# Quantising the last LayerNorm's rows from the residual sum in PSUM, with ScalarE copying the sum for the result

**Profile.** How to read it: one execution, slowest core, us unless ns; L and a number is a source line. 1 busy time by engine, 2 the same in 40 slices (tenths; PEclk the granted TensorE clock), 3 DMA queues, 4 the chain that set the end, 5 groups by cost and what they waited for, 6 DMA issues and landing times. The chain is left out here.

```text
span 289.9 us, 4143 instructions
## 1 busy us (share of the span) xinstructions
PE 274.0 (95%) x1490; PEld 198.6 (69%) x1490; DVE 218.6 (75%) x467; ACT 148.4 (51%) x234; POOL 101.5 (35%) x74
## 2 busy tenths in 40 slices
PE   7999999999989999999998999999998599999985
PEld 7679998999988694547455558658657347755444
DVE  2758788988966797504899796988797888646992
ACT  1455399920585334334455644853726733715671
POOL 1106750003002000005404872684394590824530
PEclk9999999999999999999999999999999999999999
DMA  6999990068069961538443226343558100000002
GB/s 239 394 368 418 318 406 37 1 245 335 1 213 331 371 229 41 194 110 282 151 170 102 33 108 217 92 141 126 179 141 267 38 12 0 0 2 36 1 0 75
DMA packets 23410, 46.57 MB, mean 161 GB/s; under 512 B 1354, under 2 KB 9802, under 8 KB 22366
## 3 DMA queue, kind: packets, MB, share of 16 engines
q1 hardware_dynamic: 23390, 46.31, 46.4%
HBM read 44.66 MB, written 1.64 MB: 160 GB/s over the span
## 5 line engine op out<-in xcount | busy, mean ns | idle before, releaser
L558 POOL TENSOR_TENSOR ctxT_lo<-ctxT_raw,ctxT_hi 128x1448 fp32r<-128x1448 f32 (+1 forms) x10 | 33.4, 3336 | 56.2 <-ACT ctxT_hi L1132 56.2
L567 POOL TENSOR_TENSOR ctx_lo<-ctx_raw,ctx_hi 128x1536 fp32r<-128x1536 f32 (+2 forms) x14 | 34.2, 2468 | 12.5 <-ACT ctx_hi L1139 12.5
L1187 ACT ACTIVATE tt<-bank,col 128x512 f32<-128x512 f32 x23 | 15.8, 687 | 22.9 <-PE bank L867 18.3
L867 PE MATMUL bank<-w_gate,h3T 128*128 128x512 bf16 x88 | 22.6, 379 | 0.4 <-DVE hid L1620 0.4
L867 PE MATMUL bank<-w_up,h3T 128*128 128x512 bf16 x88 | 22.7, 379 | 0.0
L614 PE MATMUL bank<-hT_hi,w_lo 128*128 128x384 f32 (+1 forms) x64 | 22.5, 352 | 0.0
L616 PE MATMUL bank<-hT_hi,w_hi 128*128 128x384 f32 (+1 forms) x64 | 22.0, 344 | 0.0
L615 PE MATMUL bank<-hT_lo,w_hi 128*128 128x384 f32 (+1 forms) x64 | 21.9, 342 | 0.0
L543 POOL TENSOR_SCALAR veps<-mv 128x3 f32<-128x3 f32 (+1 forms) x4 | 2.1, 519 | 52.8 <-DVE mv L1335 52.8
L927 PE MATMUL bank<-w_down,hidT 128*128 128x512 bf16 x80 | 18.4, 379 | 0.8 <-ACT hidT L1214 0.8
L551 POOL TENSOR_TENSOR w_lo<-w_raw,w_hi 128x512 fp32r<-128x512 f32 x9 | 12.7, 1436 | 17.8 <-ACT w_hi L1070 17.8
(11 more groups left out here) (238 smaller groups left out, 773.1 us busy)
## 6 DMA issues: line engine op xcount, KB each, us to landing
ctx_raw<-in_ctx_rows SPq DMA_DIRECT2D x7, 1280.0 KB
ctxT_raw<-in_ctx_cols SPq DMA_DIRECT2D x7, 724.0 KB, 4.7
ctxT_raw<-in_ctx_cols SPq DMA_DIRECT2D x7, 720.0 KB, 8.8
raw<-in_w_gateT SPq DMA_DIRECT2D x1, 4096.0 KB, 20.8
raw<-in_w_downT SPq DMA_DIRECT2D x1, 4096.0 KB, 14.7
w_down<-in_w_upT SPq DMA_DIRECT2D x2, 1024.0 KB, 20.7
raw_rest<-in_w_upT SPq DMA_DIRECT2D x2, 1024.0 KB, 23.7
x<-in_x SPq DMA_DIRECT2D x2, 768.0 KB, 8.1
```

Source lines behind the costliest of these rows:

```text
L558: pool.tensor_tensor(ctxT_lo[:, :, t0:t1], ctxT_raw[:, :, t0:t1], as_f32(ctxT_hi[:, :, t0:t1]), ALU.subtract).then_inc(ctxT_ready[hf], 1)
L567: pool.tensor_tensor(ctx_lo[par][0:r, j0:j1, :], ctx_raw[par][0:r, j0:j1, :], as_f32(ctx_hi[0:r, j0:j1, :]), ALU.subtract).then_inc(ctx_re ...
L867: mm = pe.matmul(gu_bank(f, c)[i][0:n, :], h3T[f % 2][:, k, 0:n], w[:, k, c * 512:(c + 1) * 512], start=(k == 0), stop=(k == KD - 1))
L1187: act.activation(tt[c % 2][:, :], gu_bank(f, c)[0], ACT.Tanh, scale=sg[par]).then_inc(t_ready, NC if f == SMALL else 1)
```

**Old kernel.**

- median of 3 executions: 291.56 us (291.33 to 292.05)
- the profiled execution's own time: 291.95 us
- its span in the profile: 289.9 us
- TensorE busy: 274.0 us (95%)
- VectorE busy: 218.6 us (75%)
- ScalarE busy: 148.4 us (51%)
- GpSimd busy: 101.5 us (35%)

**Reference program.**

```python
def _layernorm(x, axis=-1, eps=1e-05):
    m = jnp.mean(x, axis=axis, keepdims=True)
    v = jnp.var(x, axis=axis, keepdims=True)
    return (x - m) / jnp.sqrt(v + eps)

def _act_quant(x):
    scale = 127.0 / jnp.clip(jnp.max(jnp.abs(x), axis=-1, keepdims=True), 1e-05)
    xq = jnp.clip(jnp.round(x * scale), -128.0, 127.0) / scale
    return x + jax.lax.stop_gradient(xq - x)

def _bitlinear(x, w):
    return jnp.einsum('bsi,oi->bso', _act_quant(x), _weight_quant(w))

# feed-forward, 512 -> 2048 -> 512
gate = jax.nn.silu(_bitlinear(x, w_gate))
up = _bitlinear(x, w_up)
out = _bitlinear(gate * up, w_down)

x = x + _L0_attn_ref(_layernorm(x), ...)
x = x + _L0_xattn_ref(_layernorm(x), ctx_1024, ctx_1024, mask, ...)
x = x + _L0_ffn_ref(_layernorm(x), ...)
```

**Modification.** VectorE now adds `psY` and x1 with one fused instruction that writes the sum to a PSUM bank and gives each row's maximum (`top`). Mean and variance are taken from that bank, a second pass takes each row's minimum (`low`), and three one-column operations make the largest distance from the mean (`am`). The rows are rounded straight from the sum: (x2 - mean) * 127 / am. `rstd` enters only the scale factors, behind the rounding. The clip of the largest value moves to the unnormalised scale. ScalarE copies the sum from the bank to SBUF `x2` for the result once `q3i` is written (`copy_x2`), and the gate product of a tile, which may overwrite the bank, waits for that copy. Tile 0 uses bank 4 where it used bank 2.

```diff
@@ semaphores and banks @@
+        top, low, above, below = (col[:, i:i + 1] for i in range(28, 32))
+        x2_copied = sem("x2_copied")
-        LN3 = 9
+        LN3 = 10
         def h3_bank(f):
-            return bank[0] if f == NT - 1 else bank[2]
+            return bank[0] if f == NT - 1 else bank[4] if f == 0 else bank[2]
@@ TensorE: gate_up and gate_up_small @@
                 if c == 0:
                     pe.wait_ge(h3T_ready, f + 1)
+                    pe.wait_ge(x2_copied, f + 1)
...
                 pe.wait_ge(h3T_ready, f + 1)
+                pe.wait_ge(x2_copied, f + 1)
@@ ScalarE @@
+            def copy_x2(f):
+
+                act.wait_ge(q3_ready, f + 1)
+                if f >= 2:
+                    act.wait_ge(res_ready, f - 1)
+                act.activation(x2[f % 2][:, :], h3_bank(f), ACT.Copy).then_inc(x2_copied, 1)
+
             def copy_up(n):
 
                 f, c = BY_POOL[n]
@@ -1244,6 +1255,7 @@
                 ctx_rows_hi(b)
                 if b < B - 2:
                     q_hi(b + 2)
+                copy_x2(f)
                 cols_hi(b + 1, 1)
                 for c in range(1 if f == SMALL else NC):
                     tanh_gate(f, c, f % 2)
@@ -1296,6 +1308,7 @@
             softmax(2)
             p_hi(2)
             q_hi(4)
+            copy_x2(0)
             cols_hi(3, 1)
             scale_y(2)
             tanh_gate(0, 0, 0, first=True)
@@ -1309,11 +1322,15 @@
             b, f, last = B - 1, NT - 2, NT - 1
             p_hi(b)
             copy_hid(f - 1, 1, psT)
+            copy_x2(f)
             scale_y(b)
             y_hi(b)
-            for c in range(NC):
+            for c in range(NC - 1):
                 tanh_gate(f, c, f % 2)
                 copy_up(c)
+            copy_x2(last)
+            tanh_gate(f, NC - 1, f % 2)
+            copy_up(NC - 1)
             for c in range(NC):
                 tanh_gate(last, c, last % 2)
                 if c < NC - 1:
@@ -1550,12 +1567,14 @@
             def ln3_sum(f, par):
                 n = P
                 dve.wait_ge(xv_mm, f + 1)
-                dve.tensor_tensor(x2[par][0:n, :], psY[0:n, :], x1[0:n, f, :], ALU.add).then_inc(x2_ready, 1)
+                dve.sem_inc(passed, 1)
+                dve.tensor_tensor_reduce(out=h3_bank(f)[0:n, :], in0=psY[0:n, :], in1=x1[0:n, f, :], scale=1.0, scalar=-3e38,
+                                         op0=ALU.add, op1=ALU.max, accum_out=top[0:n, :]).then_inc(x2_ready, 1)
 
             def ln3_mean(f, par):
                 n, n0 = P, LN3 * f
                 dve.wait_ge(x2_ready, f + 1)
-                dve.bn_stats(stats[0:n, 0, :], x2[par][0:n, :]).then_inc(ln3_step, 1)
+                dve.bn_stats(stats[0:n, 0, :], h3_bank(f)[0:n, :]).then_inc(ln3_step, 1)
                 dve.wait_ge(ln3_step, n0 + 1)
                 dve.sem_inc(passed, 1)
                 dve.bn_aggr(mv[0:n, 0, :], stats[0:n, 0, :]).then_inc(mv3_ready, 1)
@@ -1565,38 +1584,39 @@
                 ln3_round(f, par)
 
             def ln3_norm(f, par):
+
+
                 n, n0 = P, LN3 * f
-                h3 = h3_bank(f)
-                if f == 0:
-
-                    dve.wait_ge(PT_hi_ready, 9)
-                dve.wait_ge(rstd3_ready, f + 1)
-                dve.tensor_scalar(h3[0:n, :], x2[par][0:n, :], mv[0:n, 0, 0:1], rstd[0:n, 0:1],
-                                  ALU.subtract, ALU.mult).then_inc(ln3_step, 1)
+                x2p = h3_bank(f)
+                dve.tensor_reduce(low[0:n, :], x2p[0:n, :], AX.X, ALU.min).then_inc(ln3_step, 1)
+                dve.wait_ge(mv3_ready, f + 1)
+                dve.tensor_scalar(above[0:n, :], top[0:n, :], mv[0:n, 0, 0:1], CLIP_EPS * LN_EPS ** 0.5,
+                                  ALU.subtract, ALU.max).then_inc(ln3_step, 1)
+                dve.wait_ge(ln3_step, n0 + 2)
+                dve.tensor_scalar(below[0:n, :], low[0:n, :], mv[0:n, 0, 0:1], -1.0, ALU.subtract, ALU.mult).then_inc(ln3_step, 1)
+                dve.wait_ge(ln3_step, n0 + 4)
+                dve.tensor_tensor(am[0:n, :], above[0:n, :], below[0:n, :], ALU.max).then_inc(ln3_step, 1)
 
             def ln3_round(f, par):
                 n, n0 = P, LN3 * f
-                h3 = h3_bank(f)
-                dve.wait_ge(ln3_step, n0 + 2)
-                dve.tensor_reduce(am[0:n, :], h3[0:n, :], AX.X, ALU.max, apply_absolute_value=True).then_inc(ln3_step, 1)
-                dve.wait_ge(ln3_step, n0 + 3)
-                dve.tensor_scalar(am[0:n, :], am[0:n, :], CLIP_EPS, None, ALU.max).then_inc(ln3_step, 1)
-                dve.wait_ge(ln3_step, n0 + 4)
+                x2p = h3_bank(f)
+                dve.wait_ge(ln3_step, n0 + 5)
                 dve.reciprocal(ra[0:n, :], am[0:n, :]).then_inc(ln3_step, 1)
-                dve.wait_ge(ln3_step, n0 + 5)
+                dve.wait_ge(ln3_step, n0 + 6)
                 dve.tensor_scalar(s127[0:n, :], ra[0:n, :], 127.0, None, ALU.mult).then_inc(ln3_step, 1)
-                dve.wait_ge(ln3_step, n0 + 6)
+                dve.wait_ge(ln3_step, n0 + 7)
                 if f > 0:
                     dve.wait_ge(q3_turned, f)
 
 
-                dve.tensor_scalar(q3i[0:n, :], h3[0:n, :], s127[0:n, :], None, ALU.mult).then_inc(q3_ready, 1)
-                dve.tensor_scalar(fac[0:n, :], am[0:n, :], 1.0 / 127.0, None, ALU.mult).then_inc(ln3_step, 1)
-                dve.wait_ge(ln3_step, n0 + 7)
+                dve.tensor_scalar(q3i[0:n, :], x2p[0:n, :], mv[0:n, 0, 0:1], s127[0:n, :], ALU.subtract, ALU.mult).then_inc(q3_ready, 1)
+                dve.wait_ge(rstd3_ready, f + 1)
+                dve.tensor_scalar(fac[0:n, :], am[0:n, :], rstd[0:n, 0:1], 1.0 / 127.0, ALU.mult, ALU.mult).then_inc(ln3_step, 1)
+                dve.wait_ge(ln3_step, n0 + 8)
 
                 dve.tensor_scalar(sg[par][0:n, :], fac[0:n, :], winv[0:n, 0:1], 0.5, ALU.mult, ALU.mult).then_inc(sg_ready, 1)
                 dve.tensor_scalar(cf0[0:n, :], fac[0:n, :], gu_inv[0:n, 0:1], 0.5, ALU.mult, ALU.mult).then_inc(ln3_step, 1)
-                dve.wait_ge(ln3_step, n0 + 8)
+                dve.wait_ge(ln3_step, n0 + 9)
                 dve.tensor_scalar(cf[par][0:n, :], cf0[0:n, :], fac[0:n, :], None, ALU.mult).then_inc(ln3_step, 1)
 
             def copy_q3(f):
@@ -1730,6 +1750,7 @@
                 dve.wait_ge(down_mm, f + 1)
                 dve.wait_ge(hq_step, HQ * f + (HQ - NC if f == NT - 1 else HQ))
                 dve.wait_ge(stored[par], 16 * (f // 2 + 1))
+                dve.wait_ge(x2_copied, f + 1)
                 dve.scalar_tensor_tensor(res[par][0:n, :], at[0:n, :], fo[par][0:n, :], x2[par][0:n, :], ALU.mult, ALU.add).then_inc(res_ready, 1)
 
             def hidden_all(f):
@@ -1871,6 +1892,7 @@
                               ALU.mult).then_inc(hidT_ready_v, 1)
             dve.wait_ge(hq_step, HQ * last + HQ - NC)
             dve.wait_ge(stored[last % 2], 16 * (last // 2 + 1))
+            dve.wait_ge(x2_copied, last + 1)
             for half in range(2):
                 over = slice(half * D // 2, (half + 1) * D // 2)
                 dve.wait_ge(down_mm, last + half + 1)
```

**Predicted.** From 134 us on TensorE is nearly always busy, so a shorter VectorE chain pays only in its 1.3 us wait for q3i at tile 4. 291.56 - 0.45 + 0.07 gives about 291.2 us, range 290.2 to 291.9.

**Effect.** Run time went up by 1.7%.

The changed kernel took 297.05 us (median of six executions, 294.10 to 298.04) against 291.44 us before: ratio 1.0166, 95% interval 1.0141 to 1.019, so by the ratio about 4.8 us slower (the medians differ by 5.6 us). The profiled execution took 294.1 us, span 292.2 us. TensorE's granted clock, averaged over an execution, was 0.994 in the profiled one, 0.983 in the four between 296.91 and 297.30 us and 0.988 in the longest, 298.04 us.

A forecast was written before the change was run, and what follows sets the result against it.

The forecast's parts named there:

- two more one-column operations: VectorE's chain at tile 4: extra cost against the saving, about 0.2 us each, from a 0.15 us row and its gap.
- the dropped pass: VectorE at tile 4: normalising pass (0.82 us) and absolute maximum (0.69 us) become one full pass.
- the 0.45 us that I took off: Tile 4: estimated net saving in VectorE's chain, fitting into TensorE's 1.3 us wait for q3i and reaching the end.
- the wait for rstd: Tile 4: waiting for GpSimd's rstd was said to cost almost nothing, since other work fills it.
- the net of 0.36 us that I forecast: Whole kernel: 0.45 us saved at tile 4, 0.07 us given back at tile 5, from 291.56 to about 291.2 us.
- Only tile 4 pays: TensorE waits for q3i once, at tile 4, for 1.3 us; at other tiles an earlier q3i brings next to nothing.
- The sum with its maximum: VectorE's sum, which gives a maximum too, was to take about 0.07 us more.
- The rounding: VectorE's rounding, with two column operands like the normalising pass, was to take about 0.07 us more.
- GpSimd's pass at tile 5: GpSimd's 2.40 us pass over context rows, behind statistics and rstd, was to be delayed 0.07 us by the longer sum.
- ScalarE's copy holding back gate products: ScalarE, waiting for q3i, holds back a gate product at several tiles, some 0.3 us each at four: 292.6 us.

**Why the prediction was wrong.**

I forecast 291.2 us, a small gain, and 0.09 for a slowdown; the changed kernel took 297.05 us against 291.44 us (ratio 1.0166, 1.0141 to 1.019).

**The main cause.** The new maximum of the two distances (each row's largest value and its smallest, from the mean) is a VectorE operation with two SBUF tensors as inputs. At tile 4 it started inside a GpSimd pass over the context rows and stood still until that pass ended: 3.09 us for one element per partition, where it takes 0.16 us at tile 0. The rounded rows (`q3i`) came that much later, and TensorE waited 2.2 us for them. With that one operation written as a tensor_scalar, one column as the tensor and the other as its scalar operand, it took 0.21 to 0.22 us at all seven tiles, and the kernel took 292.11 us against 291.99 us (ratio 1.0005, 0.9996 to 1.0013). The other way round, a two-tensor clip in the kernel before made that one slower by a ratio of 1.0266. The Trainium skill's page "SBUF — State Buffer" says in "Who interferes with whom" that a VectorE instruction with two SBUF inputs contends with a GpSimd instruction that reads SBUF, that the pair of ports that the two engines share is an exclusive lock, and that issue order decides who blocks. The traces agree: the maximum ended at 231.58 us, and GpSimd's next pass started at 231.53 us; and where the maximum started 0.01 us ahead of the pass, at 183.74 against 183.75 us, it took 0.16 us.

**The step that failed.** I priced "two more one-column operations" at about 0.2 us each, from a row of a tensor_scalar with 0.15 us. For two of the three new ones that is right (0.20 and 0.21 us). The third has another kind of operand, and its place is beside a GpSimd pass: it cost 3.09 us in place of about 0.2 us. A row that warns of this stood in the trace of the kernel before: one and the same subtraction of two SBUF tensors took 0.56 us alone at 178.79 us and 3.67 us next to a GpSimd pass. VectorE's row and, behind the dots, GpSimd's:

```profile
221.56 3.67 DVE L1506 TENSOR_TENSOR qs_lo<-qT,qs_hi 128x400 fp32r<-128x400 f32 x1
...
221.47 3.32 POOL L558 TENSOR_TENSOR ctxT_lo<-ctxT_raw,ctxT_hi 128x1448 fp32r<-128x1448 f32 x1 [3.75 <-ACT ctxT_hi L1132]
```

GpSimd's timeline of the kernel before had a further pass from 228.58 us on, and the clip, whose place in the chain the new operation takes, started at 229.38 us, inside it. The sum had a second slip: 0.85 us for the dropped pass and its gap, less two operations of 0.2 us and two times 0.07 us, is 0.31 us, not the 0.45 us that I took off.

**What the step set off.** The table has six traces, from the start of tile 4's sum to the end of the span. Idle-filling products are matrix products whose result nobody uses, put into TensorE's waits at tile 4.

| kernel | start of the sum, us | span, us | between, us |
|---|---|---|---|
| before | 225.15 | 289.9 | 64.75 |
| changed, first trace | 224.66 | 292.2 | 67.54 |
| changed, second trace | 224.28 | 293.5 | 69.22 |
| changed, filled | 225.58 | 293.1 | 67.52 |
| one-tensor maximum | 224.90 | 290.4 | 65.50 |
| one-tensor maximum, filled | 224.92 | 289.6 | 64.68 |

With the waits filled, the two kernels that differ in the maximum (and in a longer fill for the longer wait) are 2.84 us apart here, and 2.8 us by their medians (294.41 and 291.61 us). That is the price of the held operation by itself; against the kernel before it comes to 2.3 us, since the filled one-tensor kernel is the faster of the two.

The rest goes with TensorE's clock. In both traces of the changed kernel the trace grants TensorE 1.2 instead of 2.4 GHz (0.50 in the table by stage) behind the wait of 1.7 us ahead of tile 4's scores. The scores ran slow there, and the wait for q3i hid it. In the second trace the clock fell again behind the wait of 2.13 us for q3i, the first gate and up products ran at half the clock, and 1.7 us were lost. With idle-filling products the clock stayed full and the changed kernel took 294.41 us, ratio 1.0079 (1.0061 to 1.0097), although the maximum was held for 3.08 us. The Trainium skill's page "TensorE: Matmul & The Clock Gate" says in "What's actually happening" that the throttled state is the default and that activity releases it; the filled runs agree. So of the 4.8 us about 2.3 us are left with the fill and some 2.5 us went with it. I gave the clock no thought, since it was full in every slice of the page before.

Executions near 297 us weren't traced, but the mean granted clock of each is known. The first trace has one stretch at half clock and a mean of 0.994, the second two and 0.988, so a stretch lowers the mean by about 0.006; the four executions of 296.91 to 297.30 us have 0.983, which would be about three. My estimate for two stretches more than in the first trace is 294.1 + 2 * 1.7 = 297.5 us, close to what they took. The longest execution doesn't fit: 298.04 us at 0.988 is 2.7 us more than the second trace at the same clock. Whether the maximum was held at tile 2 or 3 as well there, where it led GpSimd's pass by 0.01 to 0.02 us in both traces, stays open.

**Where the expected gain went.** With the one-tensor maximum, VectorE's chain at tile 4 from sum to rounded rows is 5.28 us long (224.90 to 230.18 us) instead of 5.56 us, and that includes a new standstill of 0.35 us ahead of the aggregation of mean and variance (gap 0.50 instead of 0.15 us). Without it the chain would be 0.63 us shorter; the wait for rstd, which I had put at almost nothing, was part of what fell away. But the standstill also held TensorE's scores, which wait for a VectorE copy that stands right behind the aggregation: their wait grew from 1.29 to 1.72 us, the clock fell, the nine products in front of the turn took 2.97 instead of 1.70 us, and the turn came 5.82 instead of 5.61 us behind the sum. With the wait filled it came 5.34 us behind the sum, 0.27 us sooner than in the kernel before, and the kernel took 291.61 us against 292.09 us, ratio 0.9985 (0.9972 to 0.9998).

That this is the net of 0.36 us that I forecast isn't shown. From the sum to the end the filled trace is only 0.07 us shorter than the one before (64.68 against 64.75 us), so 0.2 us of the 0.27 us went again behind the turn. And that it is the clock that took the gain rests on one pair of traces: two executions of the unfilled kernel with a full clock (291.99 and 292.06 us) were no shorter than the ten others, and of 34 executions of the kernel before, the ten with a mean clock of 0.993 or 0.994 took 291.76 us on average, the others 292.14 us.

**What held.** Only tile 4 pays: in the first trace the hold of 1.54 us at tile 5 and of 0.68 us at the last tile moved the end by no more than 0.1 us, since products that TensorE had ahead of the turn covered them; with the one-tensor maximum, not held there, the distance from tile 5's sum to the end is the same (40.7 us). The sum with its maximum delays the statistics by 0.07 us (0.78 instead of 0.71 us from start to start). The rounding takes 0.81 instead of 0.75 us. GpSimd's pass at tile 5 comes 0.08 us later behind the sum, where I had 0.07 us.

**The strongest way that I named to the other side**, ScalarE's copy holding back gate products at 292.6 us, didn't happen: at tile 4 the copy ends at 233.45 us, before h3T is written (233.48 to 233.89 us), and with the copy in place and the maximum changed alone the loss was gone.

**Open.** The standstill ahead of the aggregation at tile 4 is in five traces with the sum in PSUM, always there, not in the kernel before, and not in the run with one more short operation per tile. In each of the five, the packed trace has a transfer on the queue that brings instructions (q14) 0.66 to 0.69 us after the standstill ends. In the kernel before that transfer comes 0.67 us after VectorE started to write h3T (231.61 us), behind a gap of 0.22 us that the timeline puts down to issue. So a cost of fetching VectorE's next instructions, which the added operations moved to another place, fits. But in the run with one more short operation that transfer comes at 233.17 us with no gap near it (VectorE had stood idle for 2.15 us until 231.78 us), and no run tried the cause.

**What to carry to other kernels.**

Before a VectorE operation with two SBUF tensors goes onto a critical chain, look at what GpSimd does at that moment: its price here wasn't its size but the rest of GpSimd's pass. A one-column operand can be the scalar operand of a tensor_scalar instead; here that was worth 4.7 us by the ratios (1.0166 and 1.0005). And where TensorE already waits between bursts, price a longer wait twice: once for itself, once for the products behind it at half the clock.

**What the runs showed of the hardware that was not expected.**

- A VectorE operation on 128x1 elements took 3.09 us beside a GpSimd pass over 128x1536 elements and ended with the pass; as tensor_scalar with both columns in SBUF, one as scalar operand, it took 0.22 us inside such a pass.
- Delaying it by 0.2 us made it longer by 3.15 us at two tiles (0.16 to 3.31 and 3.32 us), since the pass then came first; where later delays put it ahead of the pass again, it took 0.16 us.
- Waits of TensorE of 1.14 and 1.72 us with 1 us of products between them were followed by a granted clock of 0.50; the same two with 1.14 and 1.29 us left it at 1.00 in the trace before. The first holds for three traces. Six idle-filling products in the second wait kept it at 1.00 in all twelve executions (means of 0.999 and 1.0).
- A second stretch of 0.50, behind a wait of 2.13 us, cost 1.7 us when gate and up products ran in it; one that fell on products with a wait behind them cost nothing at the end of the span (67.54 us from the sum of tile 4 on, with the fill and a full clock 67.52 us).
